# Expert layers as seven products of quarter matrices, with split weight operands kept in DRAM

## What was changed

Strassen's method (in a form with shared sums) replaces both layers' products. Tokens, hidden units and model width are each cut in halves; seven products of quarter matrices stand for the eight. A group is now 256 hidden units of each half, and a pass still has 8 groups. The sums of weight quarters are made and split once, in pass 0, by POOL, ACT and DVE, stored in DRAM as float16 pairs (`w1c`, `w2c`), and loaded ready-made, through rings of 8, in passes 1 to 7. The products of `hidden` and of `down` for the group before alternate on PE. DVE forms the four quarters of h from the seven products; the seven products of `down` are added into seven planes of `acc` and combined once in a pass. Scores are spread by a widening copy, four TensorE transposes and a copy, without DRAM. The loop over passes now holds all eight groups written out. Cut to its core:

```diff
-    wall = nc.dram_tensor("wall", [B, S], F32).ap()
+    w1c = nc.dram_tensor("w1c", [7 * DFF // (4 * P), P, 2048], F16).ap()
+    w2c = nc.dram_tensor("w2c", [7 * DFF // (4 * P), P, 2048], F16).ap()
...
+    PAIR, PRODUCTS, MADE, RING = 2, 7, 3, 8
+    GROUPS = FH // (PAIR * P)
+    BANK = (0, 1, 2, 1, 0, 2, 1)
+    SUMMED_FROM = (2, 3, 1, 4, 5, 6, 7)
...
+        def passes(engine, step):
+            step(0, 0, True)
+            for g in range(1, GROUPS + 1):
+                step(0, g, True)
+            with engine.Fori(1, PASSES - 1) as p:
+                for g in range(1, GROUPS + 1):
+                    step(p, g, True)
+            for g in range(1, GROUPS + 1):
+                step(PASSES - 1, g, False)
...
+            def w1_load(q):                                # SyncE; w2_load is alike
+                sp.dma_start(w1_room[:, q % RING].bitcast(F16), w1c[q]).then_inc(w1_in[q % RING], 16)
...
-            def spread_weights(b, k):                      # GpSimd
-                G.dma_start(wall[bass.ds(b, 1), :].rearrange("a (t p) -> p (a t)", p=P), w_col[k][:]).then_inc(w_out, 16)
-                pool.wait_ge(w_out, 16 * b + 16)
-                G.dma_start(w_row[k][:], bass.AP(wall.tensor, b * S, [[0, P], [1, S]])).then_inc(w_in, 16)
+            def w1_sum(n, k):                              # pass 0 alone: 4 sums for W1, 4 for W2, per group
+                    add(sum1, raw1[2], raw1[3], ALU.add, w1_summed)
...
+            def h_low(n, i, a, src):
+                pool.wait_ge(hh_ready, PRODUCTS * n + i)
+                G.tensor_tensor(ho[:, a, 1], src[:], ho[:, a, 0], ALU.subtract).then_inc(hl_ready, 1)
...
+            def w1_low(q):                                 # VectorE, pass 0 alone: 7 per group, w2_low alike
+                V.scalar_tensor_tensor(w1m[q % MADE][:, 1]..., W1_FROM[q % PRODUCTS], w1_scale,
+                                       w1m[q % MADE][:, 0]..., ALU.mult, ALU.subtract).then_inc(w1l_made, 1)
...
+            def step(p, g, more):                          # VectorE
+                for jj in range(PRODUCTS):
+                    t = at(g, jj, more)
+                    if w1_made_here(p, g) and PRODUCTS * n + jj + 2 < OPS:
+                        w1_low(PRODUCTS * n + jj + 2)
+                    if hides(p, g):
+                        if jj == 2:
+                            add(s2, h_ps[1], ha11, ALU.add, s2_made)
+                        if jj == 3:
+                            add(ha21, h_ps[1], s2, ALU.add, s4_made)
+                            add(s2, h_ps[2], s2, ALU.add, s3_made)
+                            add(ha22, h_ps[1], s2, ALU.add, h22_made)
...
+                    if w2_made_here(p) and 0 <= PRODUCTS * (n - 1) + jj + 2 < OPS:
+                        w2_low(PRODUCTS * (n - 1) + jj + 2)
+                        for tt in range(ST):
+                            dve.wait_ge(o_done, i + 1)
+                            V.tensor_tensor(acc[:, jj, tt], o[:], acc[:, jj, tt], ALU.add).then_inc(o_moved, 1)
+                    if hides(p, g) and jj == 6:            # four chained sums of h quarters
+                        add(hs3, ha11, ha21, ALU.subtract, h_summed)
...
+                    if 2 <= t <= 10:
+                        weigh(b, 0, t - 2)
...
-            def hidden(F, k):                              # TensorE
-                for kt in range(KT):
-                    for j, (w, xx) in enumerate(((w1h, xTh), (w1h, xTl), (w1l, xTh))):
-                        ins = T.matmul(h_ps[k][:], w[k][:, kt, :], xx[:, kt, :], ...)
+            def hidden(p, g, jj):
+                if jj == 3:
+                    pe.wait_ge(s2_made, n + 1)
+                if jj == 6:
+                    pe.wait_ge(h22_made, n + 1)
...
+                for a in range(PAIR):
+                    for kt in range(KH):
+                        for j, (wp, xp) in enumerate(((0, 0), (0, 1), (1, 0))):
+                            ins = T.matmul(h[:, a], w[:, wp, kt, a * P:(a + 1) * P], xo[:, jj, xp, kt], ...)
+            def down(p, g, jj):
+                pe.wait_ge(hl_ready, PRODUCTS * m + SUMMED_FROM[jj])
+                for tt in range(ST):
+                    since(pe, o_moved, i - 3)
+                    for a in range(PAIR):
+                        for j, (hp, wp) in enumerate(((0, 0), (0, 1), (1, 0))):
+                            ins = T.matmul(o_ps[(2 * q + tt) % 4][:], ho[:, jj, hp, a, tt * P:(tt + 1) * P], w[:, wp, a], ...)
+            def step(p, g, more):
+                for jj in range(PRODUCTS):
+                    if hides(p, g):
+                        hidden(p, g, jj)
+                    if 41 <= t <= 44:
+                        turn(p + 1, 2 * (t - 41))
+                    if g or p:
+                        down(p, g, jj)
```

More of the change, by code:

```diff
@@ L861, in experts, with since, at, hides @@
         block = c.enter_context(nc.Block())
[L862 to L878, removed]
+        def passes(engine, step):
[7 more added lines that the diff above has]
+                step(PASSES - 1, g, False)
+        def since(engine, semaphore, value):
+            if not isinstance(value, int) or value > 0:
+                engine.wait_ge(semaphore, value)
+        def at(g, jj, more):
+            return PRODUCTS * (g - 1) + jj if more and g else -1
+        def hides(p, g):
+            return not isinstance(p, int) or p < PASSES - 1 or g < GROUPS
+        def w1_made_here(p, g):
+            return isinstance(p, int) and p == 0 and g < GROUPS
+        def w2_made_here(p):
+            return isinstance(p, int) and p == 0
         def tiles(t, b):
@@ L884, in _ @@
         def _(sp):
[L885 to L908, removed]
@@ new lines, in w2_load, with w1_make @@
+            def w2_load(q):
+                sp.dma_start(w2_room[:, q % RING].bitcast(F16), w2c[q]).then_inc(w2_in[q % RING], 16)
+            def w1_make(n, jj):
+                q = PRODUCTS * n + jj + 2
+                if q < OPS:
+                    w1_store(q)
+                if n + 1 < GROUPS:
+                    if jj == 0:
+                        raw1_load(n + 1, 2)
+                    if jj == 3:
+                        raw1_load(n + 1, 3)
+                        sp.wait_ge(w1_summed, 4 * n + 4)
+                        raw1_load(n + 1, 0)
+                    if jj == 4:
+                        raw1_load(n + 1, 1)
+                elif jj == 4:
+                    for k in range(MADE):
+                        sp.wait_ge(w1_out[k], 16 * ((OPS - 1 - k) // MADE + 1))
+                    for k in range(RING - MADE):
+                        w1_load(k)
+                if n == GROUPS - 1 and jj >= 5:
+                    first_of_ring(jj - 5)
@@ new lines, in first_of_ring, with w2_make @@
+            def first_of_ring(i):
+                q = OPS - MADE + i
+                sp.wait_ge(h_done, q + 1)
+                w1_load(RING - MADE + q % MADE)
+            def w2_make(m, jj):
+                q = PRODUCTS * m + jj + 2
+                if q < OPS and q >= 0:
+                    w2_store(q)
+                if m >= 0 and m + 1 < GROUPS:
+                    for k in {0: [2], 1: [1], 3: [0], 4: [3]}.get(jj, []):
+                        raw2_load(m + 1, k)
+                if m == GROUPS - 1 and jj == 4:
+                    for k in range(MADE):
+                        sp.wait_ge(w2_out[k], 16 * ((OPS - 1 - k) // MADE + 1))
+                    for k in range(RING - MADE):
+                        w2_load(k)
+                if m == GROUPS - 1 and jj == 6:
+                    for i in range(MADE):
+                        q = OPS - MADE + i
+                        sp.wait_ge(o_done, 2 * q + 2)
+                        w2_load(RING - MADE + q % MADE)
@@ new lines, in step @@
+            def step(p, g, more):
+                n = p * GROUPS + g
+                for jj in range(PRODUCTS):
+                    if w1_made_here(p, g):
+                        w1_make(n, jj)
+                    elif hides(p, g):
+                        if isinstance(p, int) and p == 0 and jj == 0:
+                            first_of_ring(2)
+                        if more or PRODUCTS * g + jj + RING < GROUPS * PRODUCTS:
+                            sp.wait_ge(h_done, PRODUCTS * n + jj + 1)
+                            w1_load((PRODUCTS * g + jj + RING) % OPS)
+                    if w2_made_here(p):
+                        w2_make(n - 1, jj)
+                    elif more or PRODUCTS * (g - 1) + jj + RING < OPS:
+                        sp.wait_ge(o_done, 2 * PRODUCTS * (n - 1) + 2 * jj + 2)
+                        w2_load((PRODUCTS * (g - 1) + jj + RING) % OPS)
@@ new lines, in _ @@
+            with nc.allow_non_contiguous_dma("b1 by hidden unit"):
+                sp.dma_start(b1c[:], b1.rearrange("(c p) -> p c", p=P)).then_inc(bias_in, 16)
+            for k in range(2):
+                sp.dma_start(x1t[k][:], tiles(x1, k)).then_inc(first_in[k], 16)
```

(257 more changed lines are left out.)

551 lines of the change are left out of this document (343 added, 208 removed).

## The program it belongs to

```python
def reference(...):
    x = x + tanh(g_xattn[0]) * long_conv(ctx, ctx, layernorm(x), ssm_kernel, D, 8)   # first half: "conv"
    x = x + tanh(g_ffn[0]) * ffn(layernorm(x), ...)                                  # second half: "experts"
    return x

def ffn(x, W_r, b_r, W1, b1, W2, b2):            # x: 16 x 512 x 1024, W1: 1024 x 4096, W2: 4096 x 1024
    weights = einsum('bsd,do->bso', x, W_r).squeeze(-1) + b_r
    topk_vals, topk_idx = top_k(weights, 256)    # per batch row; threshold = the last of topk_vals
    sel_mask = weights > threshold
    xg = take_along_axis(x, topk_idx)
    h = gelu(einsum('bkd,df->bkf', xg, W1) + b1)
    blk = einsum('bkf,fd->bkd', h, W2) + b2
    vals = blk * (top scores, zero where not above the threshold)
    return zeros.at[topk_idx].add(vals) + x * (~sel_mask)
```

## Where the time went without the edit

| quantity | value |
|---|---|
| time, median of 3 runs | 4858.38 us (4856.93 to 4859.31) |
| profiled execution: own time, span | 4855.44 us, 4853.9 us |
| granted TensorE clock, mean | 0.981 of full speed |
| busy: PE, DVE, ACT, POOL | 4588.8, 3125.8, 1998.7, 1898.0 us |
| DMA over the span | 631.86 MB, 130 GB/s |

### Profiler output for the unedited kernel

The page is one execution under the profiler, slowest core; times in us unless marked ns, Lnnn a source line. Parts: engine busy times, 40 slices in busy tenths (PEclk is TensorE's granted clock), DMA queues, the critical chain, the costliest instruction groups (busy, mean ns, idle before and its releaser), DMA issues.

```text
span 4853.9 us, 85450 instructions
## 1 busy us (share of the span) xinstructions
PE 4588.8 (95%) x28032; PEld 2773.5 (57%) x28032; DVE 3125.8 (64%) x6283; ACT 1998.7 (41%) x3008; POOL 1898.0 (39%) x1442
## 2 busy tenths in 40 slices
PE   3999999999999999359999999999999999999997
PEld 2888888888888887224444444444444444444443
DVE  4778888888878876347556456566565575565443
ACT  4444444444444433034344344334344443343332
POOL 0999999999999999200000000000000000000000
PEclk9999999999999999579999999999999999999998
DMA  3334444444444433455455465365454554553432
GB/s 96 93 98 121 123 132 130 126 125 121 124 131 132 125 98 96 143 190 122 131 165 126 139 176 158 97 153 163 131 143 156 174 126 131 152 146 115 138 104 57
DMA packets 453656, 631.86 MB, mean 130 GB/s; under 512 B 28464, under 2 KB 324400, under 8 KB 453488
## 3 DMA queue, kind: packets, MB, share of 16 engines
q1 hardware_dynamic: 422416, 512.11, 37.5%
q0 software_dynamic: 31072, 117.48, 7.8%
HBM read 545.28 MB, written 84.22 MB: 130 GB/s over the span
## 4 chain that ended last, share of the span: by engine, by line
PE 54%; DMA 2%; DVE 1%; ACT 1%; issue 0%; POOL 0%; SPq 0%; DVEq 0%; ACTq 0%; POOLq 0%
PE o_ps L1322 27%; PE h_ps L1313 27%; PE xt_ps L1299 1%; DMA wall<-w_col 1%; DMA out_dram<-x1t,put_row 0%; DMA br_all<-in_L_ffn_b_r_dram 0%; ACT hf L1052 0%; DVE w1l L1164 0%; ACT L1052 0%; DVE x1t L1170 0%; ACT w1h L1011 0%; DMA x1t<-x,get_row 0%; DMA w_row<-wall 0%; ACT hh L1055 0%; ACT x1t L1024 0%
## 5 line engine op out<-in xcount | busy, mean ns | idle before, releaser
L751 PE MATMUL y_ps<-kvh,toep 128*128 128x288 f16 x9216 | 1743.7, 286 | 16.6 <-POOL kvl L374 13.0
L751 PE MATMUL y_ps<-kvl,toep 128*128 128x288 f16 x4608 | 1318.9, 286 | 0.0
L751 PEld LDWEIGHTS y_ps<-kvh,toep 128*128 128x128 f16 x9216 | 902.4, 98 | 240.0 <-issue 13.4
L1313 PE MATMUL h_ps<-xTh,w1h 128*128 128x512 f16 x2048 | 776.2, 379 | 4.1 <-DVE w1l L1164 1.6
L1322 PE MATMUL o_ps<-w2h,hh 128*128 128x512 f16 x2048 | 776.2, 379 | 0.0
L1322 PE MATMUL o_ps<-w2l,hh 128*128 128x512 f16 x2048 | 776.2, 379 | 0.0
L1322 PE MATMUL o_ps<-w2h,hl 128*128 128x512 f16 x2048 | 776.2, 379 | 0.0
L1313 PE MATMUL h_ps<-xTh,w1l 128*128 128x512 f16 x2048 | 776.2, 379 | 0.0
L1313 PE MATMUL h_ps<-xTl,w1h 128*128 128x512 f16 x2048 | 776.2, 379 | 0.0
L1259 DVE SCALAR_TENSOR_TENSOR acc<-o_ps,scale,acc 128x512 f32<-128x512 f32 x512 | 368.6, 746 | 472.2 <-PE o_ps L1322 472.2
L374 POOL TENSOR_TENSOR kvl<-kv,kvh 128x1152 f16<-128x1152 f32 x256 | 604.1, 2382 | 108.6 <-ACT kvh L472 108.4
(11 more groups left out here) (152 smaller groups left out, 5478.4 us busy)
## 6 DMA issues: line engine op xcount, KB each, us to landing
w1r<-in_L_ffn_W_dram SPq DMA_DIRECT2D x257, 512.0 KB, 7.5
w2r<-in_L_ffn_W_dram SPq DMA_DIRECT2D x257, 512.0 KB, 5.9
toep<-kpad SPq DMA_DIRECT2D x256, 256.0 KB, 4.0
x_row<-in_x_dram SPq DMA_DIRECT2D x66, 512.0 KB, 3.6
c_row<-in_ctx_dram SPq DMA_DIRECT2D x65, 512.0 KB, 5.1
f_row<-in_x_dram SPq DMA_DIRECT2D x65, 512.0 KB, 3.4
w_part<-in_L_ffn_W_dram SPq DMA_DIRECT2D x256, 128.0 KB, 2.8
out_dram<-x1t POOLq DMA_DIRECT2D x16, 2048.0 KB, 8.0
```

The lines of the kernel that those rows point to most:

```text
L751: ins = T.matmul(y_ps[:, at % YB, :, 0:PAIRS], toep[k][:, tp, d], kvp[k][:, mt], start=(mt == 0 and q == 0), stop=(mt == lt and q == 2))
L1313: ins = T.matmul(h_ps[k][:], w[k][:, kt, :], xx[:, kt, :], start=(kt == 0 and j == 0), stop=(kt == KT - 1 and j == 2))
```

## Forecast, written ahead of the run

The prediction took TensorE to set the time in the experts' stage, with VectorE setting pass 0. Its terms: 4858 - 332 + 60 + 84 + 10 + 15 - 15 = 4680, plus 20 for unforeseen waits: 4700 us, range 4600 to 4840.

## Timing with the edit

Change in run time: +0.25%.

The kernel became slightly slower: 4869.58 us median (4861.68 to 4879.61, 10 runs) against 4857.23 us (4853.41 to 4860.31, 10 runs) of the kernel before; the ratio is 1.0025, with an interval of 1.0016 to 1.0033. The profiled execution has a span of 4868.7 us against 4853.9.

A forecast was written before the change was run, and what follows sets the result against it.

The forecast's parts named there:

- The products on TensorE: Experts' stage: 10,752 matmuls of 256 columns and 5,376 of 512 take 2322 us, 332 us less than 2654.
- So pass 0 loses about 60 us: Pass 0, where weight operands are made: VectorE needs near 350 us, TensorE 290, so about 60 us are lost.
- the first group: First group of the experts' stage: it has no output products to alternate with, which costs 10 us.
- One low weight part on VectorE: Pass 0: each split of a low weight part takes 1.28 us, 112 of them 143 us.
- the additions and copies of output products: Pass 0 on VectorE: 112 additions of about 0.75 us from PSUM, 84 us.
- Waits in passes 1 to 7: Chained sums and ranking hold back PSUM banks, and transposes wait for ScalarE: 12 us a pass, 84 us.
- The start: Before the experts: scores skip DRAM, but sums and splits of x are added; 15 us less.
- The end: After the last products: sums on GpSimd, scaling and gating ahead of four serial scatters add 15 us.
- The strongest way to end slower: Alternating chain of products falls behind; each of 448 product pairs waits 0.9 us more: 5100 us; slower given chance 0.09.
- the unforeseen: Whole kernel: 20 us added to the sum of 4680 us for waits not foreseen.

## Review

### Why the prediction was wrong

The main cause of the outcome: making the weight operands in pass 0 costs 217 us. With the making left out altogether the kernel took 4652.6 us instead of 4869.6. The saving of 320 us on the products is real, and this took back two thirds of it; waits in the later passes, some 25 us in each but the last, and a longer end took the rest. Below, what a pass takes beyond the time of its products (310 us in pass 0) is called its loss.

- **The products on TensorE** were to need 2322 us, 332 less. They need 2334: a matmul of 256 columns goes at 0.109 us, one of 512 at 0.216. This step was right. The Trainium skill ("TensorE: Matmul & The Clock Gate", section "Back-to-back issue gap") gives N/2.4 + 2.5 ns for a single matmul at full clock, an estimate of 109 ns for 256 columns, and the trace agrees. The same section gives about 131 ns for 512 columns in a real kernel; here it is 216, and the measurement decides.
- **"So pass 0 loses about 60 us"** is the step that failed. It added up VectorE's work, 350 us, and let the busiest engine set the pass. But the pass took 515 us and lost 205 (60 had been foreseen, and 10 for the first group), and no engine was busy for more than 401. With VectorE's low weight parts left out it was busy for only 225 of 437 us, and TensorE still lost 127 us. What sets pass 0 is a ring of waits: GpSimd's sums, ScalarE's high parts and VectorE's low parts of one group wait for each other in three queues, each in program order, and the sums of h that free TensorE's banks stand in VectorE's queue behind them. Leaving out the sums alone brings the loss to 109 us, the low parts alone to 127, both to 55. With one sum put ahead of two others and all work kept the kernel took 4852.5 us, 17 less, though VectorE was busy for 20 us more. How much of the sums' share is waiting for them, and how much is VectorE's own work getting slower beside them, the runs do not part.
- **A price taken from another setting.** One low weight part on VectorE was put at 1.28 us, measured where GpSimd had next to nothing to do. In pass 0 the 63 that met nothing on GpSimd took 1.27 us, the other 47 took 2.13 in the mean. That VectorE's work came to 354 us, near the forecast, with the sums on GpSimd left out is in part luck: low parts took 154 us for 143, the additions and copies of output products 72 for 84.
- **The half clock** (1.2 of 2.4 GHz) was not in the sum at all: 43 of the 205 us are matmuls at wider spacing after pauses.
- **Waits in passes 1 to 7** were put at 84 us on top of the 40 that the kernel before already lost; they are 118. The prediction had VectorE's chained sums here, and TensorE did wait 49.4 us for them. It did not have TensorE's wait for low parts of h behind the scatters on GpSimd (42.7 us in six passes); with the scatters further apart that was gone, 43.5 us of waiting for VectorE stood in its place, and the kernel took 4867.4 us.
- **The start** was to gain 15 us and lost 1.6. Without making it came 10 us earlier: the first operands are made there.
- **The end** was put 15 us longer; it is 11 us.
- **The strongest way to end slower** named the alternating chain of products. That chain kept pace: without the making, pass 0 lost 13 us. The time ended on the slower side by another way.

By its terms: 135 us too little for pass 0, 34 for the later passes, 17 for the start, 12 for the products, less 4 at the end and the 20 put in for the unforeseen. That makes 174 on top of 4700, or 4874, where 4869.6 was measured; the terms are read from one execution of each kernel.

### What to carry to other kernels

A one-time preparation that is shared out over several engines can cost far more than the busy time of its busiest engine, when its links wait for each other in queues that each run in program order: here 205 us were lost where that sum gave 60. Trace who waits for whom before giving it the price of its work. Operations that free the matrix engine's banks look ill placed in a queue behind an operation that waits for a third engine; no run here moved them, so what that would bring is not shown. When a wait is taken away, look at what it was holding up: with the scatters further apart the next wait took over all of the time, and with one sum made earlier 7 of the 24 us.

### What the runs showed of the hardware

VectorE and GpSimd hold each other up, and it depends on where VectorE reads. From the timeline of pass 0 of the changed kernel:

```profile
2327.44 6.63 POOL L1079 TENSOR_TENSOR w_room<-w_room 128x1024 f32<-128x1024 f32 x2
2328.49 0.68 DVE L1580 TENSOR_TENSOR ha<-h_ps,s 128x512 f32<-128x512 f32 x1
...
2347.62 2.36 POOL L1079 TENSOR_TENSOR w_room<-w_room 128x1024 f32<-128x1024 f32 x1 [4.37 <-DVE w_room L1443]
2348.66 1.87 DVE L1580 TENSOR_TENSOR hs<-ha 128x512 f32<-128x512 f32 x1
2350.56 0.69 DVE L1580 TENSOR_TENSOR ha<-ha 128x512 f32<-128x512 f32 x1
```

The additions at 2328.49 and 2348.66 us both met a sum of weight quarters on GpSimd. The first has one operand in PSUM and took 0.68 us. The second has both in SBUF and took 1.87, where the one at 2350.56, with nothing on GpSimd beside it, took 0.69. Seven such additions of pass 0 started during a weight sum and met nothing else on GpSimd, with 1.32 to 1.71 us of it left, and each ended 0.55 us after the sum did. It is not the weight sums alone: the last of a group's four sums of h (`hs<-ha,hs`) met GpSimd's low parts of h and took 1.53 us in six groups, and still 1.43 in the mean in the kernel without making, which has no weight sums. GpSimd's sums took 2.36 us in the mean in 26 cases with no large VectorE operation on two SBUF operands beside them, and 2.69 in the other 35. The Trainium skill ("SBUF — State Buffer", section "SBUF: two separate sides") says that a VectorE operation with two SBUF inputs and a GpSimd operation that reads SBUF contend for a shared pair of ports, and that the one that starts first holds it for its whole length. The traces agree: the operation with an operand in PSUM is not slowed, and the one that came second ended a fixed time after the first.
